# First attention of a fused two-layer kernel: four heads per score matmul, high and low products in one contraction, halves spread through DRAM

## The edit

The contraction of 128 rows now holds four heads (32 rows) four times: query high parts twice and rests twice, against key high part, rest, high part, rest. One matmul of 128 queries by 4 x 77 keys then gives the whole scores of four heads, and a unit has two matmuls in place of four. ScalarE writes the high part straight from PSUM as fp32r; VectorE writes the rest straight from PSUM. Both are stored to DRAM and read back by four transfers each, which lay them out on the 128 rows. The GpSimd spread of keys is one instruction for a batch. The statistics of the norm are taken one group earlier, and its application is divided in two parts; the order of the steps that share `psM` is another; `o` has two buffers.

```diff
+        qh = sb("a_qh", [128, GB * S], F32R)
+        ql = sb("a_ql", [128, GB * S], F32R)
+        kh = sb("a_kh", [128, GB * KEYS], F32R)
+        kl = sb("a_kl", [128, GB * KEYS], F32R)
+        q_parts = nc.dram_tensor("q_parts", (2, 2, D, GB * S), F32, kind="Internal").ap()
+        k_parts = nc.dram_tensor("k_parts", (2, 2, D, GB * KEYS), F32, kind="Internal").ap()
+        q4 = [sb(f"a_qfour{p}", [128, QUADS, GB * S], F32R) for p in range(2)]
+        k4 = sb("a_kfour", [128, QUADS, GB * KEYS])
+        kbd = [sb(f"a_kbd{p}", [128, GB, QUADS, QK], F32R) for p in range(2)]
...
-                def repeat(t, kept, twice, g):
-                    for a in range(2):
-                        sp.wait_ge(kept, 2 * g + a + 1)
-                        sp.dma_start(t[half_rows[1 - a], a], t[half_rows[a], a]).then_inc(twice, 16)
+                def spread_k(g, p):
+                    sp.wait_ge(kh_done, g + 1)
+                    sp.dma_start(k_parts[p, 0], kh[:].bitcast(F32)).then_inc(k_out, 16)
+                    sp.wait_ge(kl_done, g + 1)
+                    sp.dma_start(k_parts[p, 1], kl[:].bitcast(F32)).then_inc(k_out, 16)
+                    hold(sp, k_out, 32 * g + 32, passed)
+                    if later(g, 1):
+                        hold(sp, k_four, 64 * g, passed)
+                        hold(sp, kbd_done, GB * g, passed)
+                    for r in range(4):
+                        sp.dma_start(k4[32 * r:32 * r + 32],
+                                     k_parts[p, r % 2].rearrange("(j i) c -> i j c", j=QUADS)).then_inc(k_four, 16)
+                def spread_q(g, p):
+                    sp.wait_ge(qh_done, g + 1)
+                    sp.dma_start(q_parts[p, 0], qh[:].bitcast(F32)).then_inc(q_out, 16)
+                    sp.wait_ge(ql_done, g + 1)
+                    sp.dma_start(q_parts[p, 1], ql[:].bitcast(F32)).then_inc(q_out, 16)
+                    hold(sp, q_out, 32 * g + 32, passed)
+                    if later(g, 1):
+                        hold(sp, q_four, 64 * g, passed)
+                    if later(g, 2):
+                        hold(sp, s_done, UNITS * (g - 1), passed)
+                    for r in range(4):
+                        sp.dma_start(q4[p][32 * r:32 * r + 32].bitcast(F32),
+                                     q_parts[p, r // 2].rearrange("(j i) c -> i j c", j=QUADS)).then_inc(q_four, 16)
...
+                def add_bo(g):
                     pool.wait_ge(xn_done, GB * g + GB)
                     nc.gpsimd.tensor_tensor(xg(g), xg(g), P("bo0").unsqueeze(1).to_broadcast([128, GB, D]),
                                             ALU.add).then_inc(bo_added, 1)
-                def spread_keys(g, p):
+                def spread_keys(g, p, batches):
+                    pool.wait_ge(k_four, 64 * g + 64)
                     if later(g, 2):
                         pool.wait_ge(s_done, UNITS * (g - 1))
-                    for a in range(2):
-                        for b in range(GB):
-                            if b == 0:
-                                pool.wait_ge(kparts_done, 2 * g + a + 1)
-                            nc.gpsimd.tensor_tensor(
-                                kbd[p][:, b, a, :].rearrange("p (h k) -> p h k", h=HH),
-                                kparts[:, a, b, :].unsqueeze(1).to_broadcast([128, HH, KEYS]),
-                                P("kmask").unsqueeze(2).to_broadcast([128, HH, KEYS]), ALU.mult).then_inc(kbd_done, 1)
...
+                    for b in batches:
+                        nc.gpsimd.tensor_tensor(
+                            kbd[p][:, b].rearrange("p j (h k) -> p j h k", k=KEYS),
+                            k4[:, :, b * KEYS:(b + 1) * KEYS].unsqueeze(2).to_broadcast([128, QUADS, 4, KEYS]),
+                            P("kmask").unsqueeze(1).unsqueeze(3).to_broadcast([128, QUADS, 4, KEYS]),
+                            ALU.mult).then_inc(kbd_done, 1)
                 norm(0)
-                spread_keys(0, 0)
+                pool.wait_ge(params_in, 16)
+                add_bo(0)
+                spread_keys(0, 0, (0, 1))
+                norm(1)
+                spread_keys(0, 0, (2, 3))
                 pool.wait_ge(vx_clear, 1)
                 nc.gpsimd.memset(vx[1][:], 0.0).then_inc(vx_clear, 1)
-                def step(g, p):
-                    norm(g + 1)
-                    spread_keys(g + 1, 1 - p)
-                    rest_of_queries(g + 1, 1 - p)
-                over_groups(pool, lambda g: step(g, 0), step, lambda g: None)
+                def step(g, p, after_next=True):
+                    add_bo(g + 1)
+                    spread_keys(g + 1, 1 - p, (0, 1))
+                    if after_next:
+                        norm(g + 2)
+                    spread_keys(g + 1, 1 - p, (2, 3))
+                step(0, 0)
+                with pool.Fori(0, G // 2 - 2) as h:
+                    step(2 * h + 1, 1)
+                    step(2 * h + 2, 0)
+                step(G - 3, 1)
+                step(G - 2, 0, after_next=False)
...
-                def split_keys(g, a):
-                    dve.wait_ge(k_twice, 32 * g + 32)
-                    if later(g, 1):
-                        dve.wait_ge(kbd_done, 2 * GB * g)
-                    nc.vector.tensor_scalar(kparts[:, a].bitcast(U32), kT[:, a].bitcast(U32), HIGH, None,
-                                            ALU.bitwise_and).then_inc(kcut_done, 1)
-                    dve.wait_ge(kcut_done, 2 * g + a + 1)
-                    nc.vector.tensor_tensor(kparts[64:128, a], kT[64:128, a], kparts[64:128, a],
-                                            ALU.subtract).then_inc(kparts_done, 1)
...
+                def rest_of_keys(g, bank=psM):
+                    dve.wait_ge(kh_done, g + 1)
+                    if later(g, 1):
+                        dve.wait_ge(k_out, 32 * g)
+                    nc.vector.scalar_tensor_tensor(kl[:], bank[:, 0:GB * KEYS], P("bk0"), kh[:].bitcast(F32),
+                                                   ALU.add, ALU.subtract).then_inc(kl_done, 1)
+                def rest_of_queries(g, bank=psM):
+                    dve.wait_ge(qh_done, g + 1)
+                    if later(g, 1):
+                        dve.wait_ge(q_out, 32 * g)
+                    nc.vector.scalar_tensor_tensor(ql[:], bank[:, 0:GB * S], P("bq0"), qh[:].bitcast(F32),
+                                                   ALU.add, ALU.subtract).then_inc(ql_done, 1)
...
-                def step(g, p, again_next, prev=True, nxt=True):
+                def step(g, p, again, prev=True, nxt=True, after_next=True):
                     for u in range(UNITS):
                         if prev and u == 0:
                             keep_values(g, p, 2)
-                        if nxt and u >= UNITS - 2:
-                            keep_values(g + 1, 1 - p, u - UNITS + 2)
                         if u < UNITS - 1:
                             shift(g, u + 1)
                         elif nxt:
                             shift(g + 1, 0)
+                        if nxt and u == 0:
+                            rest_of_keys(g + 1)
+                            if prev:
+                                normalise(g + 1, (2, 3))
                         if u % 2 == 0 and (prev or u):
-                            divide(g if u else g - 1, (u // 2 - 1) % GB)
-                        if u == 0 and nxt:
-                            stats_of(g + 1, 1 - p, again_next)
-                        if u == 3 and prev:
+                            divide(g if u else g - 1, p if u else 1 - p, (u // 2 - 1) % GB)
+                        if nxt and not prev and u == 1:
+                            normalise(1, range(GB))
+                        if nxt and u == (2 if prev else 3):
+                            rest_of_queries(g + 1)
+                        if prev and u == 4:
                             residual(g - 1)
-                        if u in (2, 3) and nxt:
-                            split_keys(g + 1, u - 2)
-                        if u == 1 and nxt:
-                            normalise(g + 1)
+                        if nxt and after_next and u == 5:
+                            stats_of(g + 2, p, again)
+                        if nxt and u >= UNITS - 2:
+                            keep_values(g + 1, 1 - p, u - UNITS + 2)
+                        if nxt and after_next and u == UNITS - 1:
+                            normalise(g + 2, (0, 1))
                         if not prev and u == 5:
...
                 def scores(g, p, u):
                     n = UNITS * g + u
                     b, half = u // 2, u % 2
-                    pe.wait_ge(kbd_done, 2 * GB * g + GB * half + b + 1)
-                    if u < 2:
-                        pe.wait_ge(qh_done, 2 * g + u + 1)
-                        pe.wait_ge(ql_done, 2 * g + u + 1)
+                    pe.wait_ge(kbd_done, GB * g + b + 1)
+                    if u == 0:
+                        pe.wait_ge(q_four, 64 * g + 64)
```

(171 more changed lines are left out.)

10 lines of the change are left out of this document (removed).

## What the kernel has to compute

```python
# x: (64, 128, 128), ctx: (64, 77, 128); 16 heads of width 8
def xattn0(queries, ctx):                       # queries = layernorm(x)
    q = split_heads(queries @ Wq + bq)          # (64, 16, 128, 8)
    k = split_heads(ctx @ Wk + bk)              # (64, 16, 77, 8)
    v = split_heads(ctx @ Wv + bv)
    scores = einsum('bhqd,bhkd->bhqk', q, k) / sqrt(128)
    o = einsum('bhqk,bhkd->bhqd', softmax(scores), v)
    return merge_heads(o) @ Wo + bo
x = x + xattn0(layernorm(x), ctx)               # the stage of this change
x = x + ffn0(layernorm(x))                      # ternary weights, GELU
x = x + xattn1(layernorm(x), ctx)               # one head
x = x + experts(layernorm(x))                   # top 2 of 8
```

## The kernel as it stood

| quantity | before |
|---|---|
| time, median of 3 runs | 1148.21 us (1147.73 to 1151.56) |
| span of the profiled execution | 1148.5 us |
| PE busy over the span | 978.1 us (85%) |
| VectorE busy | 741.9 us (65%) |
| GpSimd busy | 680.0 us (59%) |
| ScalarE busy | 571.9 us (50%) |
| key spread on GpSimd, all of it | 158.4 us in 128 instructions |
| score maximum and subtraction on VectorE | 101.2 us and 102.3 us, 128 each |

### Profiler output for the unedited kernel

One profiled execution on the slowest core, in us unless ns is written; L12 is line 12 of the kernel. 1 busy time (PEld: TensorE's weight loads), 2 busy tenths in 40 slices (PEclk: granted clock), 3 DMA queues, 4 the chain that ended last, 5 costly groups with the idle time before them and its releaser, 6 DMA issues. The chain is left out here.

```text
span 1148.5 us, 24544 instructions
## 1 busy us (share of the span) xinstructions
PE 978.1 (85%) x6530; PEld 856.6 (75%) x6530; DVE 741.9 (65%) x2486; ACT 571.9 (50%) x1116; POOL 680.0 (59%) x587
## 2 busy tenths in 40 slices
PE   4999999999999995999788888950989989898890
PEld 3888899898989884999466566540879878788780
DVE  6898988888898985774577667653334444344330
ACT  2666666666666653555245445420545545454450
POOL 6555666555555634442227777775477777677664
PEclk8999999999999997999568778755989999899995
DMA  3111111111111004000112222223344444444432
GB/s 117 32 35 30 29 37 45 30 29 29 33 31 29 15 11 165 1 0 1 29 31 76 76 73 80 77 63 93 53 60 58 64 56 62 55 62 60 58 45 20
DMA packets 73303, 55.97 MB, mean 49 GB/s; under 512 B 8321, under 2 KB 67713, under 8 KB 73122
## 3 DMA queue, kind: packets, MB, share of 16 engines
q1 hardware_dynamic: 48242, 36.90, 11.7%
q0 software_dynamic: 24896, 18.11, 11.6%
q10 hardware_dynamic: 128, 0.53, 0.2%
HBM read 26.64 MB, written 23.48 MB: 44 GB/s over the span
## 5 line engine op out<-in xcount | busy, mean ns | idle before, releaser
L1664 POOL DMA_INDIRECT out<-d_y,d_numbers x144 | 232.8, 1617 | 110.2 <-issue 84.6
L1733 ACT ACTIVATE d_hT<-d_psU,d_w 128x256 f32<-128x256 f32 x288 | 130.8, 474 | 109.9 <-PE d_psU L1773 105.6
L1773 PE MATMUL d_psU<-d_xT,d_w 128*128 128x256 f32 x576 | 157.3, 397 | 31.8 <-DVE d_w L1684 29.2
L304 POOL TENSOR_TENSOR a_kbd<-a_kparts,par 128x616 fp32r<-128x616 f32 x128 | 158.4, 1272 | 30.5 <-DVE a_kparts L385 30.5
L681 PE MATMUL a_psO<-a_vx,a_probsT 128*128 128x128 f32 x1280 | 163.9, 275 | 0.0
L1782 PEld LDWEIGHTS d_psY<-d_w,d_hT 128*128 128x128 f32 x1152 | 154.1, 195 | 7.9
L1196 POOL DMA_INDIRECT rows<-c_drow,c_slot x128 | 124.3, 971 | 53.8 <-issue 40.8
L1782 PE MATMUL d_psY<-d_w,d_hT 128*128 128x128 f32 x1152 | 154.4, 278 | 0.0
L681 PEld LDWEIGHTS a_psO<-a_vx,a_probsT 128*128 128x128 f32 x1280 | 153.3, 192 | 0.0
L1773 PEld LDWEIGHTS d_psU<-d_xT,d_w 128*128 128x128 f32 x576 | 101.8, 197 | 46.8 <-issue 36.4
L548 ACT ACTIVATE a_probs<-a_shifted 128x616 f32<-128x616 f32 x128 | 91.9, 718 | 66.4 <-DVE a_shifted L406 66.3
(11 more groups left out here) (201 smaller groups left out, 1773.5 us busy)
## 6 DMA issues: line engine op xcount, KB each, us to landing
d_xt<-rows SPq DMA_DIRECT2D x72, 130.0 KB, 2.3
W<-weights SPq DMA_DIRECT2D x8, 578.0 KB, 6.9
X<-x_in SPq DMA_DIRECT2D x16, 256.0 KB, 2.6
a_qT<-a_qT SPq DMA_DIRECT2D x32, 128.0 KB, 2.2
out<-X SPq DMA_DIRECT2D x16, 256.0 KB
a_ctx<-ctxT SPq DMA_DIRECT2D x16, 154.0 KB, 2.7
a_kT<-a_kT SPq DMA_DIRECT2D x32, 77.0 KB, 2.0
c_ctx<-ctxT SPq DMA_DIRECT2D x16, 154.0 KB, 2.4
```

The source lines that it names most:

```text
L304: nc.gpsimd.tensor_tensor(kbd[p][:, b, a, :].rearrange("p (h k) -> p h k", h=HH), kparts[:, a, b, :].unsqueeze(1).to_broadcast([128, HH, K ...
L1664: nc.gpsimd.indirect_dma_start(out, bass.IndirectOffsetOnAxis(ap=numbers[k][:, j:j + 1].bitcast(U32), axis=0), y[k % 2][:, j, :], None, co ...
L1733: nc.scalar.activation(hT[k % 2][:, c, :], psU[c][:, 0:TT], ACT.Gelu, bias=w[k][:, 2 * FF + c:2 * FF + c + 1]).then_inc(gelu_done, 1)
L1773: mm(psU[c][:, 0:TT], w[(k + ahead) % 4][:, c * 128:(c + 1) * 128], xT[(k + ahead) % 2][:], start=True, stop=True).then_inc(up_done, 1)
```

## On the chip

The kernel now needs 2.9% more time.

| kernel | median us | ratio to before (95% interval) |
|---|---|---|
| before | 1147.97 (1145.85 to 1151.56, 4 runs) | |
| after | 1180.03 (1174.70 to 1189.24, 4 runs) | 1.0288 (1.0256 to 1.0320) |

The change costs 32.1 us. The profiled execution of after is the slowest of its four, with a span of 1187.5 us, 39.0 us more than that of before. The difference lies in the first attention: the last matmul with the values (`a_psO`) begins at 476.1 us instead of 438.0, and what follows takes about as long as before. The first of these matmuls begins at 35.7 us instead of 31.5, so the start pays 4.2 us; the other 33.9 us are spread over the groups. Medians in this document take in all runs and ratios only the fast ones: of the ten runs with both orders put back, one (1133.43 us) lies 11 us under the others, and the highest counts as slow beside it.

The account below looks back on a forecast made before the run. The prediction took TensorE to bound the first attention: 36 us saved, less 9 for exponential and bank hand-overs, less 4 for the first group's DRAM transfers, makes 23 us, giving 1125 us, range 1105 to 1147 in 8 of 10 cases.

Parts of the forecast that it names:

- Tighter hand-overs of the one shared bank and the exponential: First attention: exponential often ending last and tighter hand-overs of the shared PSUM bank take 0.6 us per group, 9 us.
- TensorE sets the pace: First attention: TensorE bounds, so removing two of four score matmuls per unit saves about 0.28 x 128 = 36 us.
- TensorE's 93.2 us of busy time in 96: First attention: PE busy 93.17 us of a 96 us stretch, VectorE 86.07, taken to show TensorE sets the pace.
- The transfers through DRAM: Query and key halves through DRAM: some 5 us to spare in steady groups; only the first group pays, about 4 us.
- The way to the other side that was named: Norm pieces wait out GpSimd key spreads, PE too: 16 x 3 = 48 us lost against 36, about 1160 us; slower 0.11.

Follow-up runs that it names:

- both orders put back: The changed kernel with VectorE's masked copy of values again ahead of maximum and subtraction, and the residual add ahead of the division: 1146.64 us, ratio 0.9968.

## Afterwards

### Why the prediction was wrong

The main cause: the change put two readers of the shared PSUM bank at a worse place in VectorE's program, and TensorE waits for them in every group. With nothing but the residual add moved ahead of the division and the masked copy of the values moved ahead of the maximum and subtraction, the changed kernel took 1146.6 us instead of 1180.0: all of the loss of 32 us. The copy alone gave 12.6 us back, the residual alone 18.5. The account closes: 33.4 us for the two places, 4.2 us for a later start, less the 6.3 us that two score matmuls fewer turned out to be worth, make 31.3 of the 32.1 us.

The bank passes from projection to reader to projection, and each engine works through its instructions in order, so a reader that stands behind an instruction with a later wait keeps the bank that long. The residual stood behind a division that waits for matmuls which TensorE issues after the projection that the residual reads; TensorE then sat 1.46 us until the add was done. The masked copy stood behind the maximum, the subtraction and a division, and TensorE waited 1.63 us. Before the change the residual ran in a unit without a division and the copy ahead of the maximum. The Trainium skill, PSUM — Partial Sum Buffer, section "Engine vs sequencer instructions", states that the queues of ScalarE, VectorE and GpSimd are strictly first in, first out; the trace agrees: VectorE stood idle 1.48 us ahead of the division, and for the last 1.15 us of it the projection that the residual reads had ended.

Point by point:

- *Tighter hand-overs of the one shared bank and the exponential cost 0.6 us per group.* This is the step that made the loss: the sum had 9 us for both, and the two readers' places alone cost 33.4. The waits on the bank were 43.6 us in 11 groups, 4.0 us each; not all of that came back when they went, because part moved to the exponential and the subtraction. The new order of VectorE's steps was in the diff, and the sum priced it without following any one hand-over through both programs.
- *TensorE sets the pace, so two score matmuls less are worth 0.28 us in each of 128 units, 36 us.* Wrong as well. With the residual and the copy both moved ahead, issuing the scores twice cost only 6.3 us. In the unit whose rows the prediction used, the exponential ended at 216.67 and the transposes began at 216.75, so scores shorter by 0.29 us had 0.08 us to gain there, with nothing else moved, before the transposes met the exponential. When the scores got shorter, the transposes waited for the exponential (24.1 us in 12 groups, against 2.0 before the change) and the scores for the subtraction (17.0 against 8.3). With half the exponential left out the pair cost 9.0 us and the kernel gained some 8 to 10 us, so the exponential is the first of the holders and not the only one. What stands behind it is read from the waits, which moved to VectorE's subtraction and copies; a kernel with less VectorE work was not run, so this part stays open.
- The prediction read TensorE's 93.2 us of busy time in 96 as proof that it sets the pace. With each score matmul needlessly doubled it was busy 94.2 us of 96, and the doubling cost 6.3 us, about a sixth of the 36 us of issue time that it added. The Trainium skill, Perfetto Trace Analysis, section "Identifying the Most-Contended Engine", says that matmul busy time is not a good measure of how near TensorE is to its limit, because the matmuls are pipelined, and sends the reader to the matmul operations done, as a share of the peak, and to the busy share of the weight loads. The traces agree on the first: with the residual and the copy moved ahead and the scores once, matmuls were busy 89.8 us of 96 while the weight loads were busy 77.4. On the second they don't decide it: with the scores doubled the weight loads were busy 84.9 of 96, as before the change (85.9), and taking the second pair away again saved the same 6.3 us.
- *The transfers through DRAM have some 5 us to spare, and only the first group pays, about 4 us.* Right in the main: the start is 4.2 us later, the first scores waiting 7.5 us for the spread queries, and no wait of TensorE in the later groups names the spread keys or queries, though a query read took 4.4 us to land. With the residual and the copy moved ahead the second group waited 2.7 us for its queries too. The 5 us to spare were not measured.
- *The way to the other side that was named: norm pieces beside long GpSimd instructions, about 1160 us.* The time did end there and beyond, by another mechanism, so the nearness of the two is luck. In the changed kernel all 64 pieces of the norm took 336 to 345 ns.

### What to carry to other kernels

Where one buffer is handed from engine to engine, write down for each hand-over what stands ahead of its reader in that engine's program, and what that in turn waits for; a reader behind an instruction that waits for later work of the producer is a round trip between engines that no busy time shows. Before pricing work that is taken off the busiest engine, ask what the next instruction of that engine waits for: here the shorter scores for the most part brought the transposes sooner to the exponential. A cheap test is to issue the work in question twice: where the second copy is almost free, taking it away again gains as little.

### What the runs showed of the hardware that was not expected

With the residual and the copy moved ahead, the norm's pieces did meet GpSimd. In that kernel's timeline GpSimd spreads keys from 207.34 to 211.83, and VectorE's next two pieces take 1.55 us, where such a pair took 0.59 elsewhere in the same trace. The pair ends at 212.17, 0.34 us after GpSimd, which is the length of one piece:

```profile
207.34 4.49 POOL L327 TENSOR_TENSOR a_kbd<-a_kfour,par 128x1232 fp32r<-128x1232 f32 x2
...
210.62 1.55 DVE L394 TENSOR_SCALAR a_xn<-X,a_mv,a_rstd 128x128 f32 x2
```

All 64 pieces took 31.4 us, against 18.9 in the changed kernel as it was: 0.8 us of VectorE's time per group, where the prediction had put 3 us of TensorE's on such meetings. In the changed kernel as it was the pieces came late enough: in one group GpSimd had finished at 199.38, and they began at 199.54. What the meeting costs in kernel time was not run. The Trainium skill, SBUF — State Buffer, section "SBUF: two separate sides", states that a VectorE instruction in a mode that uses both port pairs and a GpSimd instruction exclude each other for the whole instruction. The trace fits this, the longest piece in that kernel being 1404 ns against a median of 340; no run shows in which mode a piece runs.
